# Half-width denominator layout, reordered start-up and block-turn work, and y_n on GpSimd for 13 of 16 tiles

**Trace summary.** One profiled execution on the slowest core, in us unless ns is written; L12 is line 12 of the kernel. 1 busy time (PEld: TensorE's weight loads), 2 busy tenths in 40 slices (PEclk: granted clock), 3 DMA queues, 4 the chain that ended last, 5 costly groups with the idle time before them and its releaser, 6 DMA issues.

```text
span 254.4 us, 9547 instructions; the slowest of 8 cores (252.1 to 254.4 us)
## 1 busy us (share of the span) xinstructions
PE 216.7 (85%) x3511; PEld 172.2 (68%) x3511; DVE 189.2 (74%) x421; ACT 139.2 (55%) x285; POOL 116.5 (46%) x211
## 2 busy tenths in 40 slices
PE   7799181979998799999977799999975999999880
PEld 2385160656896578888857578798853887887760
DVE  6787618774579986767988985567997788788774
ACT  2477422235936735669844575769464436536560
POOL 4240115426247450807394444335475436855443
PEclk9999959599999979999997999999997999999998
DMA  5996000000000000000000000000000000000001
GB/s 127 291 287 206 1 3 0 4 3 0 4 3 3 0 23 5 23 3 23 4 24 3 21 4 3 24 3 23 3 23 3 24 3 23 23 4 23 23 22 43
DMA packets 7197, 8.48 MB, mean 33 GB/s; under 512 B 624, under 2 KB 6768, under 8 KB 7152
## 3 DMA queue, kind: packets, MB, share of 16 engines
q1 hardware_dynamic: 6864, 7.61, 9.7%
q10 hardware_dynamic: 288, 0.26, 0.3%
HBM read 5.77 MB, written 2.10 MB: 31 GB/s over the span
## 4 chain that ended last, share of the span: by engine, by line
PE 56%; DVE 14%; issue 11%; ACT 7%; POOL 5%; DVEq 4%; ACTq 1%; POOLq 0%
PE ps L1066 9%; PE ps L1175 7%; PE ps L1215 7%; PE ps L1204 5%; PE ps L1279 5%; PE ps L1398 4%; DVEq L674 3%; PE ps L1076 3%; PE ps L1269 3%; PE ps L1098 3%; PE ps L1255 3%; DVE uT L830 2%; PE ps L1294 2%; POOL probs L355 2%; DVE qk_sum L724 1%
## 5 line engine op out<-in xcount | busy, mean ns | idle before, releaser
L313 POOL TENSOR_TENSOR ln_ve<-ln_mv,eps_col 128x1 f32<-128x1 f32 x40 | 11.2, 280 | 100.5 <-DVE ln_mv L676 100.4
L1215 PE MATMUL ps<-w_projT,uT 128*128 128x256 f32 x240 | 34.2, 296 | 0.6 <-ACT uT L396 0.6
L1215 PEld LDWEIGHTS ps<-w_projT,uT 128*128 128x128 f32 x240 | 31.4, 200 | 3.1 <-issue 2.9
L475 ACT ACTIVATE hid_u<-ps,x_rstd 128x512 f32<-128x512 f32 x30 | 20.5, 687 | 15.2 <-PE ps L1175 15.2
L830 DVE TENSOR_TENSOR uT<-ps,uT 128x512 fp32r<-128x512 f32 x30 | 19.7, 687 | 7.5 <-ACT uT L396 7.3
L355 POOL TENSOR_TENSOR probs<-raw,causal_sub 128x512 f32<-128x512 f32 x16 | 21.2, 1324 | 7.2 <-ACT raw L396 7.2
L396 ACT ACTIVATE raw<-ps 128x512 f32<-128x512 f32 x16 | 9.5, 595 | 26.1 <-PE ps L1255 26.1
L316 POOL TENSOR_TENSOR ln_rstd<-ln_ve,minus_half 128x1 f32<-128x1 f32 x24 | 21.5, 894 | 3.5 <-POOL ln_ve L313 0.2
L823 DVE SCALAR_TENSOR_TENSOR hid_u<-hid_u,hid_neg_mean,ln_w_rows 128x512 f32<-128x512 f32 x30 | 21.3, 749 | 1.6
L396 ACT ACTIVATE uT<-ps 128x512 fp32r<-128x512 f32 x30 | 16.9, 596 | 8.2 <-PE ps L1204 8.0
L1175 PE MATMUL ps<-w_fcT,x1T_hi 128*128 128x512 f32 x64 | 21.4, 416 | 0.0
(11 more groups left out here) (164 smaller groups left out, 526.3 us busy)
## 6 DMA issues: line engine op xcount, KB each, us to landing
out<-out_sb SPq DMA_DIRECT2D x16, 128.0 KB, 1.7
x_all<-x SPq DMA_DIRECT2D x3, 512.0 KB, 10.1
hid_u<-w_fc_t SPq DMA_DIRECT2D x1, 1024.0 KB, 11.2
v_pad<-w_proj_t SPq DMA_DIRECT2D x1, 1024.0 KB, 14.0
k_tok<-w_kqv_t SPq DMA_DIRECT2D x3, 256.0 KB, 6.5
ln_w_rows<-ln_w SPq DMA_DIRECT2D x1, 512.0 KB, 8.8
x_all<-x ACTq DMA_DIRECT2D x2, 128.0 KB, 2.9
x_all<-x SPq DMA_DIRECT2D x2, 128.0 KB, 2.8
```

Source lines behind the costliest of these rows:

```text
L475: sc.activation(hid_of(n)[:, half * HALF_F:(half + 1) * HALF_F], ffn_bank(n)[half], ACT.Gelu, scale=x1_rstd[:, n % 4:n % 4 + 1], accum_out ...
L1215: op = te.matmul(y_out(n), uT_of(n, i)[:, c * P:(c + 1) * P], w_projT[:, c], start=i == 0 and c == 0, stop=i == 1 and c == FC - 1)
```

**Timings so far.**

| | before |
|---|---|
| median of 3 runs | 259.18 us (257.47 to 267.03) |
| the profiled execution: own time, span of its slowest core | 255.97 us, 254.4 us |
| PE busy | 216.7 us (85%) |
| DVE busy | 189.2 us (74%) |
| ACT busy | 139.2 us (55%) |
| GpSimd busy | 116.5 us (46%) |

**Task.**

```python
x = x + layernorm(attention(layernorm(x)))
x = x + layernorm(ffn(layernorm(x)))

# attention: linear, causal
q, k = elu(x @ Wq.T) + 1, elu(x @ Wk.T) + 1          # v = x @ Wv.T
kv_cumsum, k_cumsum = cumsum(k outer v), cumsum(k)    # along the sequence
out = (q . kv_cumsum) / clip(q . k_cumsum, 1e-6)      # one denominator per token and head
attention = out @ Wo.T

# ffn: W_fc (1024 x 256) and W_proj (256 x 1024) made ternary by their absolute mean
ternary(W) = sign(W / g) * min(round(|W / g|), 1)     # g = mean(|W|) + 1e-6
h = gelu(x @ ternary(W_fc).T)                         # exact gelu
ffn = (layernorm(h) * ln_w + ln_b) @ ternary(W_proj).T
```

**Modification.**

- The denominators of a block are laid out as 128 x 128 (partitions: half of the block, tile parity, head; columns: the tokens of one tile) in place of 128 x 256. `den_floor` and `den_invert` work on half the width, the block's denominators are 16 matmuls of 128 columns in place of 8 of 256, and two constants, `head_rows` (now with a parity axis) and `head_cols`, are made for it at the start.
- In slot 0 GpSimd masks before it serves the layernorm of the tile ahead, and PE spreads the denominators after the numerators.
- The ternary weights: all of DVE's work for them leaves slot 0; W_fc's two halves are made in slot 1 before its attention output, W_proj's two at its end. PE and ACT centre W_fc's first half later in slot 1, and the bias sums stand behind one more projection.
- `multiply_qk` of the next block moves from the end of slot r = 3 to the middle, before the ffn's centring.
- GpSimd writes y_n of tiles 0 to 12, behind the "fin" power; DVE no longer does, and keeps the last three.

```diff
--- before.py
+++ after.py
@@ -106,9 +106,10 @@
         k_sum = sb("k_sum", [P, BPB, KH, BLK])
         raw = sb("raw", [P, 2, 2 * KH, SUB])
         qk_sum = sb("qk_sum", [P, KH, BLK])
-        den = sb("den", [P, BLK // 2])
-        den_inv = sb("den_inv", [P, BLK // 2])
-        head_rows = sb("head_rows", [P, KH, P])
+        den = sb("den", [P, P])
+        den_inv = sb("den_inv", [P, P])
+        head_rows = sb("head_rows", [P, 2, KH, P])
+        head_cols = sb("head_cols", [P, 2, 2 * HD])
         den_rows = sb("den_rows", [P, KH, P])
         v_pad = sb("v_pad", [P, BPB, TB, H, 2 * HD])
         k_tok = sb("k_tok", [P, BPB, TB, D])
@@ -330,6 +331,12 @@
                 reached(pool, ffn_ve_ready, n + 1)
                 pl.tensor_tensor(ffn_rstd[:, n % 2:n % 2 + 1], ffn_ve[:, n % 2:n % 2 + 1], minus_half[:, 0:1], ALU.pow).then_inc(ln_rstd["ffn"], 1)
 
+            def normalise(n):
+
+                reached(pool, ln_rstd["fin"], n + 1)
+                pl.tensor_scalar(y_n[:, n % 2], y[:, n % 2], mv["fin"][:, 0:1], rstd["fin"][:],
+                                 ALU.subtract, ALU.mult).then_inc(y_n_ready, 1)
+
             def add_residual(n):
 
                 reached(pool, out_stored[n % 2], (n // 2) * 16)
@@ -344,7 +351,7 @@
             def one_batch(batch, first, last):
                 for t, T in slots(batch):
                     after_front = T > 0 and has_front((T - 1) % TPB, last and t > 0)
-                    if not last:
+                    if not last and T:
                         inv_std("ln1", t + 1)
                     if after_front:
                         inv_std("ln3", T)
@@ -356,10 +363,13 @@
                                      raw[:].rearrange("p j g t -> p (j g) t"),
                                      causal_sub[:].unsqueeze(1).to_broadcast([P, 4 * KH, SUB]),
                                      ALU.mult).then_inc(pool_masked, 1)
+                    if T == 0:
+                        inv_std("ln1", 1)
                     if T and not after_front:
                         inv_std("ln3", T)
                     if T >= 3:
                         inv_std("fin", T - 2)
+                        normalise(T - 3)
                     inv_std("ln2", T + 1)
                     if T >= 2:
                         ffn_inv_std(T - 2)
@@ -588,8 +598,6 @@
                     if T >= 2:
                         for half in range(2):
                             uT_hi_out(half, T - 2)
-                    if first and t == 1:
-                        fc_out(0)
                     if early:
                         if r == 0:
                             abs_sums(0, fc_nat, fc_loaded, w_projT[:].rearrange("p c d -> p (c d)"))
@@ -599,10 +607,11 @@
                             xnT_out(1, bank_x[1], blk)
                         elif r == 1:
                             kq_out_exp(1, bank_s[3], blk)
+                            fc_out(0)
+                            kq_out_exp(2, bank_s[2], blk)
                             act.wait_ge(bias_summed, 1)
                             copy(bias_pair[:], bank_s[0][0:2, 0:D]).then_inc(bias_pair_ready, 1)
                             fc_out(1)
-                            kq_out_exp(2, bank_s[2], blk)
                             act.wait_ge(bias_spread, 1)
                             copy(bias_rows[:], bank_s[0][:, 0:D]).then_inc(bias_ready, 1)
                             kq_out_exp(3, bank_x[1], blk)
@@ -658,9 +667,14 @@
             op.then_inc(causal_sub_ready, 1)
             for s in range(2):
                 own = slice(s * SUB, (s + 1) * SUB)
-                op = ve_.tensor_copy(head_rows[own].rearrange("p a (h c) -> p a h c", c=HD),
-                                     ident[own, own].rearrange("p (a h f) -> p a h f", a=KH, f=4)[:, :, :, 0].unsqueeze(3)
-                                     .to_broadcast([SUB, KH, HH, HD]))
+                for i in range(2):
+                    ve_.tensor_copy(head_rows[own, i].rearrange("p a (h c) -> p a h c", c=HD),
+                                    ident[own, own].rearrange("p (a i h f) -> p a i h f", a=KH, i=2, f=2)[:, :, i, :, 0]
+                                    .unsqueeze(3).to_broadcast([SUB, KH, HH, HD]))
+            ve_.memset(head_cols[:].rearrange("p i c -> p (i c)"), 0.0).then_inc(head_rows_ready, 1)
+            dve.wait_ge(head_rows_ready, 1)
+            for i in range(2):
+                op = ve_.tensor_copy(head_cols[:, i, i * HD:(i + 1) * HD], headblock[:, 0:P:HH])
             op.then_inc(head_rows_ready, 1)
             dve.wait_ge(consts_ready, 2)
             ve_.tensor_copy(pair_block[:].rearrange("p (e c) -> p e c", e=2),
@@ -673,6 +687,8 @@
                 ve_.bn_stats(stats[n][:], src)
                 dve.drain()
                 reached(dve, ln_ve[n], count - 1)
+                if n == "fin":
+                    reached(dve, y_n_ready, min(count - 1, TILES - 3))
                 ve_.bn_aggr(mv[n][:], stats[n][:]).then_inc(ln_mv[n], 1)
 
             def normalised(n, dst, src, count):
@@ -726,7 +742,7 @@
             def den_floor(bank, blk):
 
                 reached(dve, den_done, blk + 1)
-                ve_.tensor_scalar(den[:], bank[:, 0:BLK // 2], DEN_FLOOR, None, ALU.max).then_inc(den_read, 1)
+                ve_.tensor_scalar(den[:], bank[:, 0:P], DEN_FLOOR, None, ALU.max).then_inc(den_read, 1)
 
             def den_invert(blk):
 
@@ -938,6 +954,11 @@
                         scale_y(T - 3)
                     if after_front:
                         mask(T)
+                    if T == 1:
+                        cuts(0, bank_g0)
+                        ternary(0, 0, fc_nat, fc_flat)
+                    if front and r == 3:
+                        multiply_qk(nblk, nb)
                     if not last and T:
                         normalised("ln1", xn[:, b, r], x_all[:, TPB + t], t + 1).then_inc(xn_ready, 1)
                     if T >= 2:
@@ -954,12 +975,11 @@
                         for pair in range(2):
                             first_normalised(1, pair)
                         ahead_moments(0)
-                    if first and t == 1:
-                        above_cut(0, 1, fc_nat, fc_flat)
-                        cuts(1, bank_x[0])
-                        below_cut(1, 0, proj_nat)
                     if T:
                         split_x1T(T - 1)
+                    if first and t == 1:
+                        ternary(0, 1, fc_nat, fc_flat)
+                        cuts(1, bank_x[0])
                     reached(dve, num_done, T + 1)
                     reached(dve, den_rows_ready, T + 1)
                     ve_.tensor_tensor(oT[:].rearrange("p a (s t) -> p s a t", s=2),
@@ -970,8 +990,6 @@
                             read_kv(state_add[:], kv_out.rearrange("p s (a c) -> p s a c", a=KH), T + 2)
                         else:
                             read_kv(state[:, 1], kv_out[:, 0].rearrange("p (a c) -> p a c", a=KH), T + 2)
-                    if first and t == 1:
-                        above_cut(1, 0, proj_nat, proj_flat)
                     if T >= 2:
                         for half in range(2):
                             split_uT(half, T - 2)
@@ -981,21 +999,15 @@
                         ffn_variance(T - 2)
                     if first and t == 0:
                         normalised("ln1", xn[:, b, r], x_all[:, TPB], 1).then_inc(xn_ready, 1)
-                        cuts(0, bank_g0)
-                        ternary(0, 0, fc_nat, fc_flat)
-                        below_cut(0, 1, fc_nat)
                     if first and t == 1:
-                        ternary(1, 1, proj_nat, proj_flat)
+                        for half in range(2):
+                            ternary(1, half, proj_nat, proj_flat)
                     if early and r == 2:
                         sum_k(0, nblk, nb)
                         capped_q(nblk, nb)
                     elif front and r == 2:
                         sum_k(0, nblk, nb)
                         add_q(nblk, nb)
-                    elif front and r == 3:
-                        multiply_qk(nblk, nb)
-                    if T >= 3:
-                        normalise_y(T - 3)
                     if turns_ahead(t, last):
                         split_xnT(0, bank_s[3], nblk + 1)
                         split_xnT(1, bank_s[2], nblk + 1)
@@ -1091,24 +1103,26 @@
 
 
                 if r == 0 and g == 0:
-                    pe.wait_ge(head_rows_ready, 1)
+                    pe.wait_ge(head_rows_ready, 2)
                 reached(pe, den_inv_ready, g + 1)
                 rows = slice(r // 2 * SUB, (r // 2 + 1) * SUB)
                 for a in range(KH):
-                    op = te.matmul(bank_g1[:, D + a * P:D + (a + 1) * P], head_rows[rows, a],
-                                   den_inv[rows, r % 2 * P:(r % 2 + 1) * P], start=True, stop=True, skip_group_check=True)
```

(31 more changed lines are left out.)

**Effect.** Run time went down by 3.2%.

Against runs of the kernel before on the same chip the changed kernel takes 0.968 of the time (95% interval 0.961 to 0.976), so it is 3.2% faster: 8.2 us on the 259.18 us of before. The median of four of its runs is 259.32 us (257.66 to 260.1), but in all four of them some cores were granted a TensorE clock of about 0.86 in place of 0.95 and took 255 to 259 us for it, where runs without such cores take 250.0 to 250.3 us, so what follows compares the spans of cores with a granted clock over 0.92, here called undisturbed, over all executions of a kernel.

A forecast was written before the change was run, and what follows sets the result against it. The prediction took TensorE (85% busy) to bound most of the span, with gains only in its waits at the start and block turns: 7 + 1 + 3 + 1 = 12 us off 259.2, about 247.5 us, range 242 to 253.5.

The forecast's parts named there:

- Start: Start of the kernel: 11.8 us of TensorE's waits go, about 7 counted because DVE and ScalarE then end last.
- the bias sums: Start of the kernel: making the bias sums later gives perhaps 1 us more.
- The mask's wait: Start: GpSimd's mask no longer stands behind the next tile's moments, a 3.5 us wait of TensorE.
- The wait for the first reciprocal: Start: the first reciprocal leaves the front of the numerators, a 2.6 us wait of TensorE.
- The ternary work: Start: the ternary work leaves slot 0, where it held x1 back, a 5.7 us wait.
- Block turns: Three block turns: denominators waited 6.1 us for qk_sum; the earlier product was to win 3 us.
- DVE's lighter load: Last two slots of each block: half of 7.0 us of reciprocal and 5.3 us of y_n saved, about 1 us counted.
- About half comes back: Block turns: the earlier product delays the attention output on a gapless DVE, so 3 us of 6.1 us was counted.
- The half-width reciprocal: On DVE: saves half of 7.0 us, counting only where DVE sets the pace, in each block's last two slots.
- y_n on GpSimd: Takes 13 x 0.41 us off DVE; costs GpSimd about 0.74 us a tile, before its wait for the second layernorm.
- The feared case: GpSimd's y_n and DVE's SBUF operations delay each other on the path in 13 tiles; time stays near 256 us.

**Why the prediction was right in direction and off in its terms.**

The change brought together five edits: masking first in slot 0 with the denominators spread later, ternary weights made later, an earlier product for the denominators, a half-width reciprocal, and y_n on GpSimd. The prediction gave 247.5 us, a gain of 12 us (its own sum, 259.2 less 12, is 247.2), in a range of 242 to 253.5 us. The measured gain is 3.2%, 8.2 us on 259.18, which makes 251.0 us, and 5.7 us on the span of an undisturbed core (253.4 to 247.7 us). Faster was right; the size was too large by half against the 8.2 us and twice too large against the 5.7 us. The plain median of the changed kernel's runs, 259.32 us, lies outside the range, and the 251.0 us worked out from the ratio lies in it. Spans below are means over cores with a granted clock over 0.92, as in the two just given; they differ by up to about 1.1 us between series of the same kernel.

**The main cause of the gain** is one reordering on GpSimd. In slot 0 it used to serve the layernorm of the tile ahead before its causal mask, and so the mask waited for DVE to reach those moments: it ran at 31.3 us although its input was there at about 24.5 us. With that edit alone in the kernel before, the undisturbed span fell from 253.8 to 249.5 us, 4.3 us (3.3 us at the output projections of the profiled execution); with only the orders of slot 0 undone in the changed kernel it rose by 4.2 us, from 247.7 to 251.9. All other edits together are worth about 0.8 to 1.4 us.

**Start, forecast 8 us of gain (7 of 11.8 us of waits, and 1 for the bias sums): 4.5 measured** by the output projection of tile 2 (71.1 to 66.6 us). This is the term with the largest error. The mask's wait was named rightly, and it was right that other queues would end last instead. Three things were not seen or mis-sized.
- The wait for the first reciprocal (2.6 us) was worth nothing. With it mostly taken away beside the mask's, the span was 249.4 against 249.5 us, as TensorE then waited 1.4 us for DVE's attention output.
- The ternary work does not vanish, it moves. With its old order put back alone the span rose by 1.0 us, less than the series can tell: the old order gives back 2.5 us in slot 2 of the 3.4 us that it loses in slot 1. In its new place more of the work stands in front of the attention output of slot 1, for which TensorE now waits 1.3 to 2.5 us. The forecast counted the wait it leaves and not the slot that it enters.
- The new constants cost 0.8 us of DVE ahead of the first layernorm: TensorE's first k and q projection starts at 12.4 us on every core of the five profiled kernels that have them and at 11.6 us on every core of the three that have not. The forecast left them out. On five of the eight cores of the changed kernel the next 8 to 14 of these matmuls then ran at the clock's lower level (0.63 us each in place of 0.39; granted clock 0.50 and 0.56 on two of them, 1.00 on a core that kept it), and there this stretch ended 1.5 to 2.8 us later than on the three others. One core did so in the kernel before. That the constants bring this on is not shown: it was two to six of eight cores in the other kernels with them, and three and four in the two others without.

**Block turns, forecast 3 us from the earlier product and 1 us from DVE's lighter load: 1.2 us measured, and all of it in one turn.** "About half comes back" of the 6.1 us of waits for qk_sum was the step that failed: it took the gain as spread evenly and priced the delay behind the product too low. The first two turns became 0.7 and 0.6 us longer and the third 2.4 us shorter. With the product put back alone the span rose by 1.3 us: 0.9 and 0.4 us won in turns 1 and 2, 2.9 lost in turn 3, 1.6 us in all and not 3. In its new place the product stands in front of the ffn's centring. In turn 1 the wait of 1.6 us for it became 1.3 us for the centred rows and 0.7 us for the denominators' floor; in turn 3 a wait of 2.5 us, and 1.2 us more at the lower clock (0.61 granted), became one of 0.5 us. Turn 3 differs in that neither TensorE nor DVE has the next batch's transposes to do; that this is the reason was not tried by itself. In turn 2 the product also ran into GpSimd's mask (2.01 us in place of 1.25), but with the product late the normalise behind it met the same mask and took 1.08 us in place of 0.40, so this costs next to nothing.

**The half-width reciprocal saved 0.8 us each of four times, and no turn is seen to be shorter for it.** With the product late, the three turns of the changed kernel sum to 81.8 us, against 81.3 before. TensorE waited for the reciprocal only in slot 0 of the kernel before, and nowhere in the changed kernel. It was not tried by itself, so its value over the whole kernel stays open; at the start it brought the constants.

**y_n on GpSimd gave nothing that shows.** With y_n back on DVE the span was 247.2 us, 0.5 us less. DVE was freed of 13 x 0.41 us where it was not the last to arrive. The price was mis-sized: the forecast took GpSimd's residual add of the same shape (0.74 us) and y_n took 1.58 us in the mean, 1.22 at its shortest. The feared case, that this slows the path in each of 13 tiles, did not come: putting y_n back won 0.5 us, within the error, and not several, and in most tiles GpSimd still sat idle for 2 us or more behind y_n before the next layernorm asked for it.

That a DVE operation with two SBUF inputs and a GpSimd operation exclude each other is what the page "SBUF — State Buffer" of the Trainium skill states in the section "SBUF: two separate sides": the shared ports are an exclusive lock, held for the whole instruction. This case's trace agrees: the product of 1.25 us took 2.01 us beside the mask and ended 1.09 us after it.

**What to carry to other kernels.**

On an in-order engine, look for a short operation that waits for another engine's later work and stands ahead of one whose inputs are ready: moving one such operation in slot 0 made most of the gain of a five-part change, 4.3 of 5.7 us. Price a moved operation at both ends, the wait that it leaves and the slot that it enters, and for each occurrence by itself, since a wait is only bare where nothing else fills it. Before work is handed from DVE to GpSimd, ask which DVE operation in those slots ends last; 5.3 us of DVE work taken off bought no time here that shows. And read where a new wait stands before naming its cause: the 4.0 us for the attention output, which look like the price of the early product, stand in slots 0 and 1 and stay when the product goes back.

**What the runs showed of the hardware.**

- A GpSimd add of one column took 0.19 us alone and 1.17 us beside a DVE multiply of two SBUF tiles; the product took 1.2 to 2.0 us, and in every turn ended about 1.1 us after the GpSimd mask that it overlapped. GpSimd's y_n took 1.22 us at its shortest and 1.73 to 1.99 us in most of its first ten tiles.
- GpSimd's tensor_scalar (subtract, multiply) on 128x256 float32 costs at least 1.22 us, its add 0.74 us and DVE's tensor_scalar 0.41 us.
- DVE's reciprocal is slow by the column: 1753 ns for 256 columns and 952 for 128, where its floor operation on the same tiles took 416 and 286 ns.
- In the first k and q projections five of eight cores of the changed kernel ran 8 to 14 matmuls at the lower clock level (0.63 us each in place of 0.39), one core of the kernel before did, and between two and six cores of the six other kernels. The wait for the normalised x just ahead was 1.6 to 2.4 us on those five cores and 0.8 to 1.2 us on the three that kept their clock. Why some cores and not others stays open.
